# Shared layer: gate and up of the first half summed chunk by chunk, downs behind each batch, ternary weights through four buffers

**Profiler page.** One profiled execution on the slowest core, in us unless ns is written; L12 is line 12 of the kernel. 1 busy time (PEld: TensorE's weight loads), 2 busy tenths in 40 slices (PEclk: granted clock), 3 DMA queues, 4 the chain that ended last, 5 costly groups with the idle time before them and its releaser, 6 DMA issues.

```text
span 683.4 us, 7145 instructions
## 1 busy us (share of the span) xinstructions
PE 574.2 (84%) x1827; PEld 269.2 (39%) x1838; DVE 486.0 (71%) x617; ACT 343.1 (50%) x563; POOL 318.7 (47%) x317
## 2 busy tenths in 40 slices
PE   0008929989999998899999999998779956999996
PEld 0003404434444443454545454543334422444442
DVE  4998997998966579789998899110001138999983
ACT  4543734645522252565756232244452149898881
POOL 4763653563623764346564545155501864433200
PEclk9999978999999999899999999999999989999999
DMA  4752451463400539245565476798621972667666
GB/s 151 238 169 94 168 183 45 140 210 135 149 16 36 211 132 374 78 144 171 195 206 181 168 261 206 222 285 224 155 64 41 152 130 55 123 119 152 124 139 139
DMA packets 77846, 105.67 MB, mean 155 GB/s; under 512 B 45552, under 2 KB 45680, under 8 KB 74352
## 3 DMA queue, kind: packets, MB, share of 16 engines
q1 hardware_dynamic: 61632, 68.77, 33.3%
q0 software_dynamic: 9408, 24.12, 14.4%
q10 hardware_dynamic: 6768, 12.32, 5.1%
HBM read 72.43 MB, written 22.54 MB: 139 GB/s over the span
## 4 chain that ended last, share of the span: by engine, by line
PE 41%; issue 18%; DVE 15%; POOL 12%; DMA 9%; ACT 4%; ACTq 0%; POOLq 0%; DVEq 0%; SPq 0%
PE bank L987 15%; PE bank L1021 8%; PE bank L1063 7%; PE bank L1054 6%; DMA tx<-in_w1t_dram 3%; DMA resid<-slot_out,pos 3%; PE bank L885 3%; DVE fwd L1094 3%; DVE fwd L1097 3%; POOL resid L555 3%; POOL both L541 2%; DVE both L1113 2%; POOL slot_rows L568 2%; POOL both L547 2%; DVE region L1132 1%
## 5 line engine op out<-in xcount | busy, mean ns | idle before, releaser
L987 PE MATMUL bank<-wexp,work 128*128 x368 | 166.9, 597 | 0.3 <-issue 0.3
L530 POOL TENSOR_TENSOR src<-src,kT 128x512 f32<-128x512 f32 x32 | 42.0, 1312 | 142.5 <-ACT src L651 129.5
L1113 DVE RECIPROCAL both<-both 128x512 f32<-128x512 f32 x32 | 107.1, 3346 | 0.2
L1139 DVE SCALAR_TENSOR_TENSOR work<-work,bank 128x512 f32<-128x512 f32 x39 | 26.7, 684 | 111.4 <-ACT work L669 111.2
L987 PEld LDWEIGHTS bank<-wexp,work 128*128 128x128 f32 x368 | 68.9, 192 | 79.1 <-issue 79.1
L1021 PE MATMUL bank<-wexp,work 128*128 x184 | 86.4, 614 | 13.8 <-ACT work L709 13.2
L1054 PE MATMUL bank<-region,wexp 128*128 128x512 bf16 x250 | 59.9, 387 | 8.2 <-ACT wexp L830 4.4
L924 PE MATMUL bank<-region,rw 128*32 128x512 f32 x32 | 6.8, 942 | 70.2 <-DVE region L1132 70.2
L952 PE MATMUL bank<-region,wexp 128*128 128x512 f32 x128 | 62.2, 631 | 0.0
L1021 PEld LDWEIGHTS bank<-wexp,work 128*128 128x128 f32 x184 | 35.7, 197 | 61.0 <-issue 61.0
L1063 PE MATMUL bank<-region,wexp 128*128 128x512 bf16 x251 | 57.1, 379 | 2.6 <-DMA wexp<-wexp 2.4
(11 more groups left out here) (150 smaller groups left out, 989.4 us busy)
## 6 DMA issues: line engine op xcount, KB each, us to landing
wexp<-in_expert_w_dram SPq DMA_DIRECT2D x24, 1024.0 KB, 5.9
slot_rows<-work SPq DMA_DIRECT2D x24, 256.0 KB, 3.3
work<-slot_rows ACTq DMA_DIRECT2D x23, 256.0 KB, 4.0
slot_out<-work ACTq DMA_DIRECT2D x23, 256.0 KB, 3.8
kT<-in_ft_dram SPq DMA_DIRECT2D x20, 256.0 KB, 2.6
tx<-in_xt_dram SPq DMA_DIRECT2D x16, 256.0 KB, 2.7
work<-in_w1t_dram SPq DMA_DIRECT2D x16, 256.0 KB, 2.7
work<-in_w2t_dram SPq DMA_DIRECT2D x16, 256.0 KB, 3.3
```

Source lines behind the costliest of these rows:

```text
L530: g.tensor_tensor(out=src[:, 1], in0=src[:, 0], in1=kT[:, p], op=ALU.mult).then_inc(s_pre, 1)
L987: last = mm(ps[:, :], xeT[:, s % 2, k, :], wexp[:, bass.ds(at + (m_ * KC + k) * F, F)], start=k == 0, stop=k == KC - 1)
L1113: v_.reciprocal(h_den, h_den).then_inc(s_rec, 1)
```

**Timings so far.**

- times, us: 683.99 median of 3 (681.33 to 691.27)
- profiled execution, us: 685.17, its span 683.4
- busy, us of the span: TensorE 574.2, VectorE 486.0, ScalarE 343.1, GpSimd 318.7
- TensorE busy in 180-200, 200-220, 260-280 us: 18.81, 20.00, 16.11 of 20
- TensorE busy in 460-480, 480-500, 500-520 us: 16.74, 16.05, 15.51 of 20 (granted clock 1.00, 0.91, 0.91)
- VectorE busy in 160-180, 300-320, 460-480 us: 18.96, 19.65, 1.37 of 20

**Computes.**

```python
# recurrence (k = v = fside), per batch and channel, over 512 tokens
ek = exp(min(k, 30)); a = a*decay + ek*v; b = b*decay + ek      # forward and backward
y = sigmoid(x) * (nf+nb-ekv+euk*v) / max(df+db-ek+euk, 1e-8) * (0.8 + 0.2*tf)
# layer 0: 8 experts, the one with the largest logit, and a shared expert
logits = y @ router_w; e = argmax; xs = y * sigmoid(max)
x1 = x + silu(xs @ gate_w[e]) * (xs @ up_w[e]) @ down_w[e] \
       + silu(y @ shared_gate_w) * (y @ shared_up_w) @ shared_down_w
# layer 1: the recurrence again on x1 with other w, u, then two bit-linear products
wq = clip(round(w * rms), -1, 1) / rms          # ternary weights
xq = clip(round(x * s), -128, 127) / s          # per token
x2 = x1 + bitlinear(gelu(bitlinear(y1, w1)), w2)
```

**Modification.** In stage A TensorE multiplies each channel chunk of a batch as it comes into the four accumulators of quarters 0 and 1 (gate and up); quarters 2 and 3 are computed in whole groups behind the last chunk. The downs of a batch follow directly behind its up groups (those of the last batch stay where they are), in alternate banks. ScalarE and VectorE treat the four gates of a batch in two steps of the loop, not four; VectorE's scans are split into forward and backward with a gate between. The ternary weights go through four buffers, two of them in ex, with three units a round from round 14 on, where four stood in each of four rounds. The additions of x come in rounds 0 to 13, where they stood in rounds 13 to 16. The ratio turns of rounds 0 to 3 are spread, one before the hidden unit's transpose and the other behind it. The loads of the parameters and of the shared weights come earlier. In the last stage VectorE forms the first four products, not two, and the second turn of q1 stands behind two hidden groups.

```diff
@@ -76,22 +76,19 @@
         n = z - REST
         return n if NCH <= n < 2 * NCH else None
 
-    def ytok_tiles(k):
-
-        b, c = k // 4, k % 4
-        if b == B - 1:
-            return [4 * b + q for q in ((0,), (1, 2, 3), (), ())[c]]
-        return [k]
-
     def units_of(s):
 
         if s < 8:
             return [2 * s, 2 * s + 1]
-        return list(range(4 * (s - 10), 4 * (s - 9))) if 14 <= s < 18 else []
+        return [u for u in range(3 * s - 26, 3 * s - 23) if u < NU] if s >= 14 else []
 
     def ratios_of(s):
 
-        return [2 * s, 2 * s + 1] if s < 2 else [s + 2] if s + 2 < NCH else []
+        return [s] if s < 2 else [2 * s - 2, 2 * s - 1] if s < 4 else [s + 2] if s + 2 < NCH else []
+
+    def wbuf(u):
+
+        return (u % 2, u // 2) if u < NT else (u % 4, (u - NT) // 4 + (NT // 2 if u % 4 < 2 else 0))
 
     def w_rows(u):
         return w2t[:, u, :] if u < NT else w1t[:, (u - NT) // 4, (u - NT) % 4 * 512:((u - NT) % 4 + 1) * 512]
...
@@ -124,7 +121,7 @@
         both = sb("both", [P, 2, W])
         h_den, h_num = both[:, 0, 0:T], both[:, 1, 0:T]
         tx = sb("tx", [P, 2, T])
-        wraw = tx
+        wraw = [tx[:, 0, :], tx[:, 1, :], ex[:, 0, 0, :], ex[:, 0, 1, :]]
 
         work = sb("work", [P, 11, 512])
         gtanh = work[:, 0, :]
...
@@ -297,7 +294,13 @@
 
         def down_bank(m):
 
-            return YPS if m >= NT - TQ and m % 2 else DPS
+            return YPS if m % 2 else DPS
+
+        def gated_in(z):
+
+            k = z - FIRST
+            b, c = k // 4, k % 4
+            return [4 * b + 2 * c, 4 * b + 2 * c + 1] if 0 <= k < NT and c < 2 else []
 
         def route_1(dve, st, v_):
 
...
@@ -381,8 +384,8 @@
                     sp.wait_ge(s_gm, n - 1)
                 sp.dma_start(tx[:, n % 2], xt_v[n]).then_inc(s_x[n % 2], 16)
 
+            sp.dma_start(par[:, :, :], pvec).then_inc(s_par, 16)
             k_load(0)
-            sp.dma_start(par[:, :, :], pvec).then_inc(s_par, 16)
             k_load(1)
             x_load(0)
             x_load(1)
...
@@ -397,8 +400,9 @@
                         if n >= 1:
                             sp.wait_ge(s_stat, 2 * (n - 1) + j + 1)
                         sp.dma_start(wstat_in[:, j], w).then_inc(s_ws[j], 16)
-                if 1 <= n <= 3:
-                    sp.dma_start(wsh[:, n - 1], shared_w[n - 1]).then_inc(s_wsh, 16)
+                if n == 0:
+                    for m in range(3):
+                        sp.dma_start(wsh[:, m], shared_w[m]).then_inc(s_wsh, 16)
                 if n == 4:
                     sp.wait_ge(s_const, N_CONST)
                 if 4 <= n < NCH:
...
@@ -557,11 +561,18 @@
                                      compute_op=ALU.add).then_inc(s_resid, 16)
 
             def unit_load(u):
-                if u >= 2:
+                a = wbuf(u)[0]
+                if u < 2:
+                    pool.wait_ge(s_gm, NCH)
+                elif u < NT + 2:
                     pool.wait_ge(s_tern, u - 1)
+                elif u < NT + 4:
+                    pool.wait_ge(s_den, 2 * NCH)
+                    pool.wait_ge(s_euv, 2 * NCH)
+                    pool.wait_ge(s_src, 2 * NCH)
                 else:
-                    pool.wait_ge(s_gm, NCH)
-                g.dma_start(wraw[:, u % 2], w_rows(u)).then_inc(s_wr[u % 2], 16)
+                    pool.wait_ge(s_tern, u - 3)
+                g.dma_start(wraw[a], w_rows(u)).then_inc(s_wr[a], 16)
 
             def scatter(t):
                 pool.wait_ge(s_ytok, t + 1)
...
@@ -606,8 +617,8 @@
                         k_load(n + 2)
                     if n + 1 < 2 * NCH:
                         bonus(n + 1)
-                elif s < NS - 2:
-                    for m in range(4 * (s - 13), min(4 * (s - 12), NT)):
+                if s < NCH - 2:
+                    for m in [s] if s < NCH - 4 else [2 * s - 12, 2 * s - 11]:
                         add_x(m)
                 for u in units_of(s + 1):
                     unit_load(u)
...
@@ -753,41 +764,51 @@
             for z in range(STEPS_A):
                 n, k = chunk_at(z), z - FIRST
                 nxt = n + 1 if n is not None and n != NCH - 1 else NCH if z == NCH else None
-                if FIRST + 5 <= z < NCH + 3:
-                    down_copy(k - 5)
-                if z < NCH:
-                    squares(z)
-                if 0 <= k < NT and k % 4 == 0:
-                    logit_copy(k // 4)
-                if 0 <= k < NT - 1:
-                    gate_tanh(k)
-                if k == NT - 2:
-                    down_copy(k - 4)
-                    gate_tanh(NT - 1)
+                b, c = k // 4, k % 4
                 if z == NCH + 3:
                     act.wait_ge(s_scat, 16 * NT)
                     act.wait_ge(s_stat, NU)
                     xe_load(0)
                     xe_load(1)
-                    down_copy(NT - 5)
-                if k == NT:
                     down_copy(NT - 4)
                     xe_copy(0)
                     down_copy(NT - 3)
                     xe_copy(1)
                     xe_load(2)
                     xe_load(3)
-                    down_copy(NT - 2)
-                    down_copy(NT - 1)
+                ks = gated_in(z)
+                if ks:
+                    gate_tanh(ks[0])
+                if ks and c == 0:
+                    gate_tanh(ks[1])
                 if nxt is not None:
                     exps(nxt)
                     source(nxt)
+                if ks and c == 1:
+                    gate_tanh(ks[1])
+                if ks and c == 0:
+                    logit_copy(b)
+                if 0 <= k < NT - 4 and c == 2:
+                    down_copy(4 * b)
+                if z < NCH:
+                    squares(z)
+                if 0 <= k < NT - 4 and c == 2:
+                    down_copy(4 * b + 1)
                 if z + 1 < NCH:
                     gates(z + 1)
-                if 0 <= k < NT and k % 4 == 0:
-                    scores(k // 4)
-                for t in ytok_tiles(k) if 0 <= k < NT else ():
-                    ytok_copy(t)
+                if 0 <= k < NT - 4 and c == 2:
+                    down_copy(4 * b + 2)
+                if 0 <= k < NT - 4 and c == 3:
+                    down_copy(4 * b + 3)
+                if ks and c == 0:
+                    scores(b)
+                    ytok_copy(4 * b)
+                if ks and c == 1:
+                    for t in range(4 * b + 1, 4 * b + 4):
+                        ytok_copy(t)
+                if z == NCH + FIRST:
+                    down_copy(NT - 2)
+                    down_copy(NT - 1)
                 if z == NCH + 2:
                     act.wait_ge(s_sq, 1)
                     a_(wq[:, :, 1:2], wq[:, :, 0:1], ACT.Sqrt).then_inc(s_sq, 1)
...
@@ -801,11 +822,13 @@
                     exps(n + 1)
                 if s + 1 < NS:
                     gate_tanh(NT + s + 1)
-                for j in ratios_of(s):
+                for j in ratios_of(s)[0:1]:
                     r_out(j)
                 he_copy(s)
                 if s + 2 < NS:
                     xe_copy(s + 2)
+                for j in ratios_of(s)[1:]:
+                    r_out(j)
                 if s + 4 < NS:
                     xe_load(s + 4)
                 if n is not None and n + 1 < 2 * NCH:
...
@@ -904,11 +928,10 @@
 
             def down(m):
                 pe.wait_ge(s_h, 4 * (m // 4 + 1))
-                before = m - 1 if m > NT - TQ else m
-                if before > 0:
-                    pe.wait_ge(s_dn, before)
-                if m == NT - TQ + 1:
-                    pe.wait_ge(s_ytok, NT)
+                if m >= 2:
+                    pe.wait_ge(s_dn, m - 1)
+                if m % 2:
+                    pe.wait_ge(s_ytok, 4 * (m // 4 + 1))
                 for j in range(KF):
                     last = mm(down_bank(m)[:, :], shT[:, m // 4 % 2, j, m % 4 * P:(m % 4 + 1) * P], wsh[:, 2, j, :],
                               start=j == 0, stop=j == KF - 1)
...
@@ -935,45 +958,54 @@
                 for t in tiles:
                     if t >= 1:
                         pe.wait_ge(s_ytok, t)
+                    if t >= 4:
+                        pe.wait_ge(s_dn, t // 4 * 4)
                     four(YPS, lambda j: y0T[:, t // 4 % 2, j, t % 4 * P:(t % 4 + 1) * P], ident[:], s_ytr)
 
-            for k in range(NT):
-                b, c = k // 4, k % 4
-                yb = y0T[:, b % 2]
-                if c == 0:
-                    pe.wait_ge(s_yq, 4 * (b + 1))
-                if k == 0:
-                    pe.wait_ge(s_wsh, 48)
-                if c == 0:
-                    logits(b)
-                if k >= 2:
-                    pe.wait_ge(s_gt, k - 1)
-                for j in range(KC):
-                    last = mm(GPS[k % 2][:, :], wsh[:, 0, j, c * P:(c + 1) * P], yb[:, j, :],
-                              start=j == 0, stop=j == KC - 1)
-                    if j == KC - 1:
```

(148 more changed lines are left out.)

**Estimate beforehand.** VectorE was taken to set the pace until about 199 us. Stage A +7 and routing +1 make +8; rounds 12, ratio turns 2, last stage 2 and parameters 1 make -17: sum -9, so 675 us, 662 to 688.

**Outcome.** Change in run time: +1.3%.

The changed kernel takes 691.77 us (median, 690.58 to 692.75) where the kernel before takes 682.66 us in the same comparison: ratio 1.0128, 95% interval 1.0101 to 1.0154. It is slower by about 9 us. The ratio is formed from the fast runs of both kernels, so it is not exactly the quotient of the two medians. The prediction was 675 us, 662 to 688, and the way of the move was wrong too. The profiled execution has a span of 690.3 us against 683.4, a difference of 6.9 us.

The account below looks back on a forecast made before the run.

Parts of the forecast that it names:

- +8 for stage A and routing: Until about 199 us: +2 to +3 us for each of three batches, +7 us, and routing +1 us.
- -17 for the rest: Gains behind stage A and from earlier parameters: expert rounds 12 us, ratio turns 2, last stage 2, earlier parameters 1.
- The wait for the up group in stage A: Second chunk of a batch: VectorE's hidden product waits an estimated 5 us for quarter 3's up group; chunk grows about 7 us.
- earlier additions: Expert rounds: additions of x moved earlier, counted with three units a round and four buffers as returning 12 us together.
- The ternary units: Expert rounds: three units a round, four buffers and earlier additions return 12 us of TensorE's 13.2 us wait for gate tanh.
- The small terms: Gains of 2 us from delayed ratio turns, 2 us in the last stage and 1 us from earlier parameters.
- the early parameters: Loading the parameters earlier gives 1 us.
- the ratio turns: Start of the expert rounds: the two delayed ratio turns give 2 us.
- The last stage: First products of the last stage on VectorE, set against its 5.3 us wait, give 2 us.
- The strongest way to the other side: Up group's wait costs 10 us a batch, early weight loads delay first chunks, rounds return only half: about 692 us.

**Why the prediction was wrong.**

The changed kernel took 691.77 us where 675 were forecast, and the kernel before 682.66. The main cause is the order of instructions on two engines, TensorE and GpSimd. In stage A TensorE turns a token tile before the last up group, behind a ScalarE copy that comes late, and VectorE stands for that up group; with that turn moved behind the up group and nothing else changed, the kernel took 675.65 us where it takes 691.77. In the expert rounds GpSimd issues one addition of x in each chunk, inside a loop that has no room for it; with the additions back in the later rounds and nothing else changed, the kernel took 679.6 us. With both edits it took 663.01 us, 3% less than the kernel before. Each loss is larger than the 9 us by which the change is slower. In the forecast's sum (+8 for stage A and routing, -17 for the rest) stage A and routing measured +17.0, and the additions of x, which stood in it at no cost, +14.8; the other terms came out somewhat better than forecast.

Point by point:

- **The wait for the up group in stage A: right in mechanism, too small in size.** The prediction said that a batch's second chunk would grow by about 7 us and the other three shrink by 4 in all, +2 to +3 us a batch, 7 in all. Measured are 16.6 us: from router product to router product the three batches take 55.8, 52.8 and 53.1 us where they took 47.4, 49.8 and 47.9. Only the middle one is near the forecast (its chunks changed by -1.5, +7.3, -1.4 and -1.3 us). Two parts of the term were mis-sized. The first chunk behind a batch was to shrink by 2.5 us and shrank by 0.3, 1.5 and 0.6. And the prediction took every group at full clock, 3.60 us: behind the same wait of 3.85 us for the copy, the up group that VectorE waits for took 6.15, 4.54 and 5.30 us in the three batches, 5.2 us more in all; in the stretch of the first the granted clock was 0.84.
- **A path that the prediction did not have.** It counted VectorE's chunks only. The late hidden product also releases the four downs (14.00 us) and the three shares behind them (10.30 us), and in the changed kernel TensorE reaches the next batch's router product over this block as late as VectorE does. With the wait gone the block (13.74 and 10.30 us, no gap) stays in the loop that bounds a batch, at 48.4 us. So the shorter chunks brought nothing: even with the wait removed, batches take 49.4, 48.4 and 48.4 us, and the first scatter starts at 216.32 us; with the old order of stage A and the rest of the change it starts at 215.08.
- **The additions of x: the step that failed.** The prediction counted "earlier additions" among what returns time, and put the rounds that they go to at no cost, without giving a reason. They cost 14.8 us there: from the first down to the 12th are 146.2 us with them and 131.4 without. One addition takes GpSimd 1.7 us, of which 1.3 us lengthen its order, and the operations right behind it take 1.2 us longer, 2.5 us together. The chunk's loop over GpSimd and ScalarE (guards, exponentials, source, sources, numerator, load, bonus, addition, unit loads) then takes 13.2 us, without it 10.7, and a round has 11.6. ScalarE waits in program order for the guards, 43.3 us in all between 280 and 440 us against 16.8 with late additions, and its copies for TensorE stand behind that. Of the 14.8 us, 4.9 are low clock and no wait: behind such waits one up group took 6.76 us and one down 5.39, where a group takes 3.60; with late additions TensorE's granted clock in that stretch is 1.00, here 0.97. GpSimd's busy share in that stretch, 97.7 of 160 us, says nothing of it. With the same additions issued where GpSimd waits for ScalarE anyway, 9.6 of the 14.8 us came back. The other 5.2 us lie in rounds in which GpSimd waits 4.4 to 4.9 us for loads of k, the recurrence's input, that took over 6 us; whether the additions' transfers slow those loads stays open.
- **The ternary units: right, and undersized.** 12 us were forecast; the eight rounds from the 14th to the 22nd down take 89.0 us where they took 105.5, a gain of 16.5 us. It comes from the four buffers and the three units a round, which no run separates, and not from the early additions: with the additions of x back in front of the unit loads the rounds took the same 89.0 us.
- **The small terms: right in direction.** The first router product comes 2.7 us earlier, and with the old order of stage A and the early loads 2.4 us earlier (1 was forecast for the early parameters). From first scatter to first down the kernel gained 4.5 us, and 2.8 us from first scatter to fourth down with the additions late (2 was forecast for the ratio turns, which no run isolates). The last stage gained 2.8 us (2 was forecast), though not where it was looked for: the 5.3 us wait before the second turn is the same, and VectorE's 5.1 us wait for GpSimd's first product is gone.
- **The strongest way to the other side** named 692 us, and the time is 691.8, by chance. It held a longer wait for the up group, which happened (the second chunks grew by 9.8, 7.3 and 7.6 us, where it had 10 a batch), delayed first chunks, which did not (the first router product comes 2.7 us earlier), and half of the rounds' gain lost, which did not happen either: the gain came in full, and 16.3 us were lost in other rounds.

**What to carry to other kernels.**

An instruction moved to an engine with idle time is free only if every loop of waits that passes through it has room for it: add up the loop (here 10.7 us without and 13.2 us with the addition) and compare it with the period of the stage, and put the instruction where the engine waits already. Where an engine in program order serves two consumers, put the one on the critical engine's path ahead of the one that waits for a late copy. A change of many parts should be timed in parts: this one held gains of 26 us and losses of 33 us, and putting two of its steps at other places in the order turned +1.3% into -2.9%.

**What the runs showed of the hardware that I had not expected.**

TensorE's clock falls after short waits (3.85 us) inside a dense stage, and the work that VectorE waits for is then the slow part. The busy time of the engines of the changed kernel by stretch (the stretch, its length, busy us and instructions of TensorE, its weight loads, VectorE, ScalarE and GpSimd, then TensorE's granted clock, DMA share, GB/s):

```profile
20.00:40.00 20.00, 12.38 (x16) 4.75 (x16) 19.55 (x16) 9.41 (x19) 14.73 (x15) 0.82 0.39 118
40.00:60.00 20.00, 15.46 (x29) 5.87 (x30) 16.97 (x18) 7.40 (x15) 7.54 (x8) 0.67 0.25 79
60.00:80.00 20.00, 16.08 (x47) 8.02 (x46) 13.52 (x16) 10.99 (x23) 12.48 (x12) 0.84 0.49 158
```

TensorE was idle until 20 us and then ran only the shares of the chunks as they came, 16 and 29 matmul instructions in 20 us. The granted clock of 0.67 is a mixture of the two levels, 1.2 and 2.4 GHz. Behind a wait of 3.85 us for the copy, an up group took 6.15 us in batch 0, 4.54 us in batch 1 and 5.30 us in batch 2, against 3.60 us at full clock. In the expert rounds one took 6.76 us. The Trainium skill, page "TensorE: Matmul & The Clock Gate", section "What's actually happening", says that the array runs at 1.2 GHz when it has been idle and at 2.4 GHz when it has been busy. The traces agree: the 6.76 us are nearly twice 3.60, and the other groups lie between. With the turn behind the up group the clock from 60 to 80 us is 1.00.

In the rounds of the changed kernel one indirect DMA with addition takes 1.7 us of GpSimd's own time (1,687 to 1,959 ns), against 0.97 us for an indirect scatter and 0.6 us for a direct load of the same 256 KB. Right behind it two direct loads take 1.8 us together, where they take 1.1 us without it (1.82 and 1.10 us at the unit loads of the two kernels).
